# Routed experts: twelve row buffers for eight, empty rows written after the first loads, arrays added by quarters

## The chip, the core and the metric

One Trainium2 chip, of which the kernel uses one core. The metric is device time in microseconds of one execution; lower is better. Times are the median of several runs.

## What is computed

One decoder layer on x of 16 x 128 rows of 256 numbers: latent attention, a long convolution against a context, and a mixture of experts, each added to x. The change lies in the last one, in the reference:

```python
def _L0_ffn_ref(hidden_states, gate_w, w13, w2, sw13, sw2):
    ...
    scores = jax.nn.softmax(x @ gate_w.T, axis=-1)
    topk_w, topk_ids = lax.top_k(scores, TOP_K)
    topk_w = topk_w / (topk_w.sum(-1, keepdims=True) + 1e-20)
    ...
    def body(acc, ew):
        w13_e, w2_e, c_e = ew
        y = _swiglu(x, w13_e, w2_e)
        return (acc + c_e[:, None] * y, None)
    out, _ = lax.scan(body, jnp.zeros_like(x), (w13, w2, combine.T))
    out = out + _swiglu(x, sw13, sw2)
```

There are 2048 tokens of 256 numbers, 16 experts of width 176, of which each token uses 6, and a shared part of twice that width for every token.

## The kernel before

The program is written engine by engine: TensorE, VectorE, ScalarE, GpSimd and SyncE each run a list in program order and meet at semaphores. SyncE only issues DMAs: its queue (SP in the profile) holds row loads, stores and the writes of empty rows, in the order in which they are written. GpSimd issues the DMAs that need an address for each row or an addition.

The work has three stages. The first runs attention over 16 batches and splits all weights into high and low parts. The second runs over 16 tiles of 128 tokens: convolution, gate, the shared part, and the scatter. For each of a token's six experts, `scatter` (L639) writes the token's row of 273 numbers (256 normalized values, 16 gate weights, the token's number) into the expert's region of the tensor `routed_rows` in HBM, behind the rows that are there already. After the last tile, `make_table` and `read_table` work out the end of each expert's rows (`ends`) and where each block of 128 rows begins (`firsts`, `experts`).

The third, routed stage runs over 112 blocks of 128 rows: 96 for full blocks (`FULL`) and 16 for what is left of each expert. Behind an expert's last row, 128 empty rows are written (L515), so that its last block reads only rows that are set; the load of block 96 waits for all of these (`rows_padded`). `load_block` (L510) loads a block into one of `AHEAD` row buffers `x_blk`. TensorE turns it (L1538), multiplies it by the expert's two matrices (L1234 to L1236, then L1458 to L1462), with ScalarE and VectorE splitting and gating in between, and ScalarE evicts the result into one of four buffers `y_out` (`take_y`, L822). The engines are pipelined by hand: step s works on the first product of block s, the turning of the hidden values of s - 1, the second product of s - 2 and the turning of the rows of s + 2. Once in eight blocks each engine that needs them reads eight expert numbers or first rows into registers (`eight`, L402).

GpSimd adds a block's result to its tokens' rows in HBM (L662). Two adds to one array must not overlap, so three arrays (`ARRAYS`) take turns: the output, which holds the rest of the sum already, and two `routed_sum` arrays that were cleared at the start. An add waits for the last one to its array (`y_added`). Since the token numbers stand in the row buffer, the buffer is free only when the block's add has landed:

```python
if b >= AHEAD:
    sp.wait_ge(y_added[(b - AHEAD) % ARRAYS], ((b - AHEAD) // ARRAYS + 1) * 16)
if b == FULL:
    sp.wait_ge(rows_padded, 16 * E)
sp.dma_start(x_blk[b % AHEAD], xs[bass.ds(first, P), :]).then_inc(x_blk_loaded[b % AHEAD], 16)
```

At the end GpSimd adds the two `routed_sum` arrays (2048 x 256 numbers, 2 MB each) to the output, one DMA each (L667), the second after the first has landed (`out_summed`).

Of the kernel before, what the change touches and what calls it, by code (L numbers as in the profile page):

```python
# [11 lines left out]
ALU = mybir.AluOpType  # L12
# [9 lines left out]
E, I = 16, 176  # L22
# [22 lines left out]
TOKENS = B * S  # L45
# [4 lines left out]
NBLK = FULL + E  # L50
ARRAYS = 3
Y_BUFS = 4
DUMP = P
GATE_LINKS = 7
TABLE_LINKS = 12
AHEAD = 8


class Tile:
# [5 lines left out]
def fixed(n):  # L65
    return Tile(n, n % 2, n // 2)
# [6 lines left out]
def wait(eng, sem, value):  # L73

    if not isinstance(value, int) or value > 0:
        eng.wait_ge(sem, value)
# [21 lines left out]
def build(nc, x, ctx_t, lat_down, lat_gb, lat_up, w_o, toep, gate_w, w_up, w_dn, out):  # L98
    x2_dram = nc.dram_tensor("x2_scratch", (B * S, D), F32).ap()
    xs = nc.dram_tensor("routed_rows", (1 + ROWS, ROW), F32).ap()  # L100
    accs = [nc.dram_tensor(f"routed_sum{i}", (TOKENS + DUMP, D), F32).ap() for i in range(1, ARRAYS)]

    x2_heads = x2_dram.rearrange("(b h i) d -> h i b d", b=B, h=HS)
    out_heads = out[0:B].rearrange("b (h i) d -> h i b d", h=HS)
    out_rows = out.rearrange("b s d -> (b s) d")
# [3 lines left out]
    with ExitStack() as ctx:  # L109
# [6 lines left out]
        def sem(name):  # L116
            return ctx.enter_context(nc.semaphore(name))
# [71 lines left out]
        def carve(stage, cols):  # L189
            first = at[stage]  # L190
            at[stage] += cols
            assert at[stage] <= SCRATCH, (stage, at[stage])
            return scratch[:, first:first + cols]
# [36 lines left out]
        kv = [carve("b", DC * B * PAIRS), scratch[:, CARVED_A - DC * B * PAIRS:CARVED_A]]  # L230
        x_blk = [carve("c", ROW) for _ in range(AHEAD)]
        y_out = [carve("c", D) for _ in range(Y_BUFS)]

# [114 lines left out]
        ends_made = sem("ends_made")  # L348
# [15 lines left out]
        hb_lo_ready = sem("hb_lo_ready")  # L364
        downb_done = sem("downb_done")
        y_taken = sem("y_taken")
        out_summed = sem("out_summed")
        y_added = [sem(f"y_added{i}") for i in range(ARRAYS)]
        x_blk_loaded = [sem(f"x_blk_loaded{i}") for i in range(AHEAD)]

# [29 lines left out]
        def eight(eng, row, b, least, most):  # L400

            return nc.values_load_multi_w_load_instructions(  # L402
                row[0:1, b:min(b + 8, row.shape[1])], engines=[eng.engine], min_val=least, max_val=most,
                skip_runtime_bounds_check_because="experts and rows are held to their ranges by minima")[1]
        @block.sync
        def _(sp):
# [42 lines left out]
            for a in accs:  # L449
                rows_of = a.rearrange("(q p) c -> p q c", p=P)  # L450
                sp.dma_start(rows_of, pad_row[:, 0:D].unsqueeze(1).broadcast_to([P, (TOKENS + DUMP) // P, D])).then_inc(
                    rows_cleared, 16)
            sp.dma_start(out_rows[TOKENS:TOKENS + DUMP, :], pad_row[:, 0:D]).then_inc(rows_cleared, 16)
            with sp.Fori(1, B - 3) as b:
# [20 lines left out]
            def store_out(t):  # L475
                sp.wait_ge(out_made, t.n + 1)
                sp.dma_start(out_heads[t.n], out_sb).then_inc(out_stored, 16)
# [26 lines left out]
            def load_block(b, first):  # L504
# [4 lines that stand above are left out]
                    sp.wait_ge(rows_padded, 16 * E)  # L509
                sp.dma_start(x_blk[b % AHEAD], xs[bass.ds(first, P), :]).then_inc(x_blk_loaded[b % AHEAD], 16)  # L510

            sp.wait_ge(ends_made, 1)
            for e in range(0, E, 8):
                for end in eight(sp, ends, e, 1, 1 + ROWS - P):
                    sp.dma_start(xs[bass.ds(end, P), :], pad_row[:, :]).then_inc(rows_padded, 16)  # L515
            store_out(fixed(HS - 1))
            sp.wait_ge(spare_padded, 16)
            for i in range(2):
# [3 lines left out]
            for b in range(0, NBLK, 8):  # L522
                for i, first in enumerate(eight(sp, firsts, b, 1, 1 + ROWS - P)):
                    load_block(b + i, first)


        @block.gpsimd
        def _(pool):
            g = nc.gpsimd
# [128 lines left out]
            for b in range(NBLK):  # L658
                pool.wait_ge(y_taken, b + 1)
                wait(pool, y_added[b % ARRAYS], b // ARRAYS * 16)  # L660
                ids = x_blk[b % AHEAD][:, D + E:ROW].bitcast(U32)
                g.indirect_dma_start(targets[b % ARRAYS], bass.IndirectOffsetOnAxis(ap=ids, axis=0),  # L662
                                     y_out[b % Y_BUFS], None, compute_op=ALU.add).then_inc(y_added[b % ARRAYS], 16)
            pool.wait_ge(y_added[0], (NBLK + ARRAYS - 1) // ARRAYS * 16)
            for i in range(1, ARRAYS):
                pool.wait_ge(y_added[i], (NBLK + ARRAYS - 1 - i) // ARRAYS * 16)
                g.dma_start(out_rows[0:TOKENS, :], accs[i - 1][0:TOKENS, :], accum_op=ALU.add,  # L667
                            max_dma_last_dim=8192).then_inc(out_summed, 16)
                pool.wait_ge(out_summed, 16 * i)


        @block.scalar
        def _(act):
# [143 lines left out]
            def take_y(b):  # L817
                act.wait_ge(downb_done, b + 1)

                if b >= Y_BUFS:  # L820
                    act.wait_ge(y_added[(b - Y_BUFS) % ARRAYS], ((b - Y_BUFS) // ARRAYS + 1) * 16)
                a.copy(y_out[b % Y_BUFS], yb_b[b % 2][:, 0:D]).then_inc(y_taken, 1)  # L822

# [813 lines left out]
```

## Time and profile before

| | us |
|---|---|
| median of 3 runs | 771.55 (770.35 to 773.97) |
| the profiled execution's own time | 769.23 |
| its span, first to last instruction | 767.5 |
| attention and the tiles, up to the last scatter's issue | 464.5 |
| from there to the first row load's issue | 9.3 |
| from the first row load to the last eviction | 257.6 |
| from the last eviction to the end of the span | 36.1 |

The lower four rows part the span at 464.47, 473.78 and 731.36 us. The profile gives for each engine when it was busy, and for each idle time which engine or DMA ended it. The chain of waits follows the work back from the last instruction to what released it. A DMA's landing is counted from its issue.

### The profile page before, as it was taken

The page shows a single profiled execution, that of the slowest core. Times are in us where ns is not written, and L with a number is a line of the kernel's source. Part 1 is how long each engine was busy: PE and PEld are TensorE (multiplying, and loading weights), DVE is VectorE, ACT ScalarE, POOL GpSimd, SP SyncE. Part 2 cuts the span into 40 slices and gives each one's busy share as a digit, 9 for nine tenths or more (in the row PEclk, how much of TensorE's full clock was granted, in tenths as well). Part 3 has the DMA queues.
Part 4 walks back from the last instruction along what each step waited for, and adds up shares of the span by engine and source line. Part 5 has one row for each costly group of instructions (what it writes and reads, how often), then busy time and mean ns, then how long its engine had stood idle before and what let it go on. Part 6 is the DMA issues. An engine that isn't in the chain of part 4 may idle for free.

```text
span 767.5 us, 16120 instructions
## 1 busy us (share of the span) xinstructions
PE 658.9 (86%) x4614; PEld 594.6 (77%) x4614; DVE 506.0 (66%) x1568; ACT 378.9 (49%) x1056; POOL 417.1 (54%) x464
## 2 busy tenths in 40 slices
PE   3899999999985899999999983999999989999910
PEld 2788888888873788888888882998988988898900
DVE  3789989898865778787887861555555545555500
ACT  2677777777750243333343330555555545555500
POOL 6446454545410265656566562576776757677730
PEclk9999999999985999999999985999999999999965
DMA  3293222222220133333333239477777767777766
GB/s 106 77 308 98 81 80 89 76 90 79 88 60 28 56 106 114 104 116 103 117 107 110 80 109 211 68 126 117 126 123 124 125 102 127 115 121 126 115 112 137
DMA packets 67691, 83.57 MB, mean 109 GB/s; under 512 B 7856, under 2 KB 61744, under 8 KB 67120
## 3 DMA queue, kind: packets, MB, share of 16 engines
q0 software_dynamic: 21280, 32.31, 25.2%
q1 hardware_dynamic: 46352, 50.51, 22.9%
q8 instruction: 32, 0.52, 0.3%
q14 instruction: 27, 0.22, 0.1%
HBM read 43.53 MB, written 43.45 MB: 113 GB/s over the span
## 4 chain that ended last, share of the span: by engine, by line
PE 53%; DMA 17%; issue 9%; DVE 8%; POOL 7%; ACT 3%; SPq 0%; POOLq 0%; DVEq 0%; ACTq 0%
PE bank L1417 8%; PE bank L1408 5%; PE bank L1315 5%; DMA scratch<-routed_rows 5%; DMA out_x<-scratch 4%; DMA routed_sum<-scratch 4%; PE bank L1291 3%; PE bank L1329 2%; PE bank L1453 2%; PE bank L1235 2%; PE bank L1236 2%; PE bank L1234 2%; POOL routed_sum L662 2%; PE bank L1298 2%; PE bank L1261 2%
## 5 line engine op out<-in xcount | busy, mean ns | idle before, releaser
L662 POOL DMA_INDIRECT routed_sum<-scratch x74 | 115.3, 1558 | 50.5 <-ACT scratch L822 45.6
L639 POOL DMA_INDIRECT routed_rows<-scratch,slots x96 | 103.4, 1077 | 26.2 <-issue 26.2
L1082 DVE SCALAR_TENSOR_TENSOR scratch<-scratch,bank 128x176 f32<-128x176 f32 x112 | 44.6, 399 | 104.7 <-ACT scratch L805 104.7
L1234 PE MATMUL bank<-wu_hi,xT_hi 128*128 (+1 forms) x288 | 97.1, 337 | 3.0 <-DVE scratch L1084 1.4
L1235 PE MATMUL bank<-wu_lo,xT_hi 128*128 (+1 forms) x288 | 94.3, 327 | 0.0
L1236 PE MATMUL bank<-wu_hi,xT_lo 128*128 (+1 forms) x288 | 93.8, 326 | 0.0
L662 POOL DMA_INDIRECT out_x<-scratch x38 | 59.3, 1560 | 44.6 <-ACT scratch L822 41.9
L716 ACT ACTIVATE scratch<-bank,nmax 128x128 f32<-128x128 f32 x256 | 72.0, 391 | 18.1 <-DVE nmax L915 17.8
L805 ACT ACTIVATE scratch<-bank 128x176 f32<-128x176 f32 x112 | 35.7, 318 | 73.2 <-PE bank L1236 73.2
L1417 PEld LDWEIGHTS bank<-ident,scratch 128*128 128x128 f32 x576 | 68.1, 192 | 4.4 <-issue 0.3
L1417 PE MATMUL bank<-ident,scratch 128*128 128x128 f32 x576 | 69.5, 275 | 0.0
L1315 PEld LDWEIGHTS bank<-scratch 128*128 128x128 f32 x512 | 64.1, 193 | 2.0 <-issue 1.2
L1538 PE MATMUL bank<-ident,scratch 128*128 128x128 f32 x224 | 46.1, 289 | 21.3 <-DMA scratch<-routed_rows 20.7
L1408 PE MATMUL bank<-scratch 128*128 128x256 f32 (+1 forms) x192 | 62.4, 452 | 0.8 <-ACT lent_rest L768 0.7
L1315 PE MATMUL bank<-scratch 128*128 128x17 f32 x512 | 62.3, 254 | 1.0 <-DVE scratch L908 1.0
L1453 PE MATMUL bank<-ident,scratch 128*128 128x128 f32 x288 | 53.1, 275 | 9.7 <-DVE scratch L1081 9.5
L1234 PEld LDWEIGHTS bank<-wu_hi,xT_hi 128*128 128x128 f32 x288 | 55.3, 192 | 5.3 <-issue 5.3
L1206 DVE TENSOR_TENSOR xT_lo<-bank,xT_hi 128x256 fp32r<-128x256 f32 x112 | 46.4, 415 | 17.0 <-ACT xT_hi L814 16.8
L814 ACT CAST xT_hi<-bank 128x256 fp32r<-128x256 f32 x112 | 42.1, 376 | 27.6 <-PE bank L1538 26.7
L1235 PEld LDWEIGHTS bank<-wu_lo,xT_hi 128*128 128x128 f32 x288 | 55.4, 192 | 0.0
L1236 PEld LDWEIGHTS bank<-wu_hi,xT_lo 128*128 128x128 f32 x288 | 55.3, 192 | 0.0
L1458 PE MATMUL bank<-wd_hi,hT_hi 128*128 (+1 forms) x144 | 52.4, 364 | 2.4 <-DVE hT_lo L1095 2.2
(185 smaller groups left out, 1756.4 us busy)
## 6 DMA issues: line engine op xcount, KB each, us to landing
scratch<-routed_rows SPq DMA_DIRECT2D x112, 136.5 KB, 2.6
scratch<-in_w_up SPq DMA_DIRECT2D x16, 396.0 KB, 3.2
scratch<-in_w_dn SPq DMA_DIRECT2D x16, 288.0 KB, 3.8
routed_sum<-pad_row SPq DMA_DIRECT2D x2, 2176.0 KB, 12.0
scratch<-in_x SPq DMA_DIRECT2D x32, 128.0 KB, 2.1
out_x<-routed_sum POOLq DMA_DIRECT2D x2, 2048.0 KB, 12.6
scratch<-in_ctx_t SPq DMA_DIRECT2D x16, 192.0 KB, 2.5
routed_rows<-pad_row SPq DMA_DIRECT2D x17, 136.5 KB, 6.6
```

The lines of the kernel that those rows point to most:

```text
L639: g.indirect_dma_start(xs, bass.IndirectOffsetOnAxis(ap=slots[:, t.p * 8 + k:t.p * 8 + k + 1], axis=0), rows[t.p], None).then_inc(x_scatte ...
L662: g.indirect_dma_start(targets[b % ARRAYS], bass.IndirectOffsetOnAxis(ap=ids, axis=0), y_out[b % Y_BUFS], None, compute_op=ALU.add).then_i ...
L716: ins = a.activation(probs[:, (s % 8) * P:(s % 8 + 1) * P], score_b[r][:, (s % 4) * P:(s % 4 + 1) * P], ACT.Exp, bias=nmax[:, s:s + 1])
L1206: v.tensor_tensor(xT_lo[b % 2][:, :, :], xb_b[b % 2][:, 0:D].rearrange("p (c n) -> p c n", c=DC), xT_hi[b % 2][:, :, :].bitcast(F32), ALU. ...
L1234: mm(out_ap, s_hi, m_hi, start=first, stop=False, skip_group_check=True)
L1235: mm(out_ap, s_hi, m_lo, start=False, stop=False, skip_group_check=True)
L1236: return mm(out_ap, s_lo, m_hi, start=False, stop=last, skip_group_check=True)
L1315: ins = mm(pv_b[:, o:o + DH + 1], probsT[:, q:q + P], vals[:, h, :], start=True, stop=True)
L1408: ins = mm(conv_b[u % 2][:, 0:cols], toep_in[t.p][:, (lc - mc) * P:(lc - mc + 1) * P], kv[t.p][:, o:o + cols], start=(mc == 0), stop=(mc = ...
L1417: ins = mm(sums[:, lc * P:(lc + 1) * P], z[lc][:, s * GP:(s + 1) * GP], ident[:, :], start=(s == 0), stop=(s == SLOTS - 1), skip_group_che ...
L1453: ins = nc.tensor.transpose(dst[:, j * P:(j + 1) * P], src[:, j * P:(j + 1) * P], ident[:, :])
L1458: mm(dst, hi, wd_hi[:, cols], start=begin, stop=False, skip_group_check=True)
```

## The change

Three things change. `AHEAD` is 12, so the first twelve row loads go out without waiting and load b waits for the add of block b - 12. The 16 writes of empty rows no longer stand ahead of the last store of the second stage: eight follow the loads of blocks 0 to 7, and eight the loads of blocks 8 to 15. And each `routed_sum` array is added to the output in four DMAs of 512 rows, with a semaphore for each quarter: a quarter of the second array waits only for the same quarter of the first.

```diff
--- before.py
+++ after.py
@@ -50,10 +50,11 @@
 NBLK = FULL + E
 ARRAYS = 3
 Y_BUFS = 4
+PARTS = 4
 DUMP = P
 GATE_LINKS = 7
 TABLE_LINKS = 12
-AHEAD = 8
+AHEAD = 12
 
 
 class Tile:
@@ -364,7 +365,7 @@
         hb_lo_ready = sem("hb_lo_ready")
         downb_done = sem("downb_done")
         y_taken = sem("y_taken")
-        out_summed = sem("out_summed")
+        out_summed = [sem(f"out_summed{i}") for i in range(PARTS)]
         y_added = [sem(f"y_added{i}") for i in range(ARRAYS)]
         x_blk_loaded = [sem(f"x_blk_loaded{i}") for i in range(AHEAD)]
 
@@ -509,10 +510,10 @@
                     sp.wait_ge(rows_padded, 16 * E)
                 sp.dma_start(x_blk[b % AHEAD], xs[bass.ds(first, P), :]).then_inc(x_blk_loaded[b % AHEAD], 16)
 
-            sp.wait_ge(ends_made, 1)
-            for e in range(0, E, 8):
+            def pad_rows(e):
                 for end in eight(sp, ends, e, 1, 1 + ROWS - P):
                     sp.dma_start(xs[bass.ds(end, P), :], pad_row[:, :]).then_inc(rows_padded, 16)
+
             store_out(fixed(HS - 1))
             sp.wait_ge(spare_padded, 16)
             for i in range(2):
@@ -522,6 +523,9 @@
             for b in range(0, NBLK, 8):
                 for i, first in enumerate(eight(sp, firsts, b, 1, 1 + ROWS - P)):
                     load_block(b + i, first)
+                if b < E:
+                    sp.wait_ge(ends_made, 1)
+                    pad_rows(b)
 
 
         @block.gpsimd
@@ -662,11 +666,18 @@
                 g.indirect_dma_start(targets[b % ARRAYS], bass.IndirectOffsetOnAxis(ap=ids, axis=0),
                                      y_out[b % Y_BUFS], None, compute_op=ALU.add).then_inc(y_added[b % ARRAYS], 16)
             pool.wait_ge(y_added[0], (NBLK + ARRAYS - 1) // ARRAYS * 16)
+            def add_part(i, part):
+                rows_of = slice(part * TOKENS // PARTS, (part + 1) * TOKENS // PARTS)
+                g.dma_start(out_rows[rows_of, :], accs[i - 1][rows_of, :], accum_op=ALU.add,
+                            max_dma_last_dim=8192).then_inc(out_summed[part], 16)
+
             for i in range(1, ARRAYS):
                 pool.wait_ge(y_added[i], (NBLK + ARRAYS - 1 - i) // ARRAYS * 16)
-                g.dma_start(out_rows[0:TOKENS, :], accs[i - 1][0:TOKENS, :], accum_op=ALU.add,
-                            max_dma_last_dim=8192).then_inc(out_summed, 16)
-                pool.wait_ge(out_summed, 16 * i)
+                for part in range(PARTS):
+                    wait(pool, out_summed[part], 16 * (i - 1))
+                    add_part(i, part)
+            for part in range(PARTS):
+                pool.wait_ge(out_summed[part], 16 * (ARRAYS - 1))
 
 
         @block.scalar
```

On SP, at the entry of the routed stage, the last two of 16 writes of empty rows (L515) stood ahead of the last store (L477) and the first load (L510). Before:

```order
L515 ISA
L515 DMA routed_rows<-pad_row 128x273
L477 DMA out_x<-scratch 8x16x256 [waits out_made]
L402 TENSOR_LOAD firsts [waits table_vec,x_scattered1,table_made,x_scattered0,spare_padded]
L510 ISA
L510 DMA scratch<-routed_rows 128x273
```

And now:

```order
L464 DMA scratch<-x_scratch 128x1x256 [waits x3_made]
L478 DMA out_x<-scratch 8x16x256 [waits out_made] x4
L403 TENSOR_LOAD firsts [waits table_vec,x_scattered1,table_made,x_scattered0,spare_padded]
L511 ISA
L511 DMA scratch<-routed_rows 128x273
```

The store is followed at once by the read of the first block numbers and the loads; nothing of L515 stands ahead of them.

Further down the same queue, around the second eight empty rows, the change has first the load of block 15, then the read of `ends` and the first of these writes:

```order
L511 ISA [waits y_added0]
L511 DMA scratch<-routed_rows 128x273
L403 TENSOR_LOAD ends [waits ends_made]
L515 ISA
L515 DMA routed_rows<-pad_row 128x273
```

and behind the last of them the next block numbers and the load of block 16:

```order
L515 ISA
L515 DMA routed_rows<-pad_row 128x273
L403 TENSOR_LOAD firsts
L511 ISA [waits y_added1]
L511 DMA scratch<-routed_rows 128x273
```

Load 15 waits for the add of block 3, and load 16, which waits for that of block 4, stands behind eight writes of 136.5 KB.

On POOL, at the end of the program, the two whole sums (256 x 2048 numbers) before:

```order
L662 DMA routed_sum<-scratch 2176x256 [waits y_added2,y_taken]
L662 DMA out_x<-scratch 2176x256 [waits y_added0,y_taken]
L667 DMA out_x<-routed_sum 256x2048 [waits y_added1,y_added0]
L667 DMA out_x<-routed_sum 256x2048 [waits y_added2,out_summed]
L109 UNCONDITIONAL_BRANCH [waits out_summed]
```

And now:

```order
L666 DMA out_x<-scratch 2176x256 [waits y_added0,y_taken]
L671 DMA out_x<-routed_sum 64x2048 [waits y_added1,y_added0]
L671 DMA out_x<-routed_sum 64x2048 x3
L671 DMA out_x<-routed_sum 64x2048 [waits out_summed0,y_added2]
L671 DMA out_x<-routed_sum 64x2048 [waits out_summed1]
L671 DMA out_x<-routed_sum 64x2048 [waits out_summed2]
L671 DMA out_x<-routed_sum 64x2048 [waits out_summed3]
L110 UNCONDITIONAL_BRANCH [waits out_summed2,out_summed3,out_summed1,out_summed0]
```

The four quarters of the first array are issued in a row, and each of the second waits for its own.

## Rows read from the trace of the kernel before

**Rows 1.** Stages: length, busy us by engine (x instructions), clock, DMA busy share, GB/s.

```profile
core 0: us, PE busy (x) PEld busy (x) DVE busy (x) ACT busy (x) POOL busy (x), PEclk, DMA share, GB/s
...
455.00:473.00 18.00, 9.51 (x41) 8.29 (x40) 6.81 (x33) 2.12 (x4) 8.00 (x9) 0.59 0.90 199
...
477.00:732.00 255.00, 238.70 (x1680) 224.11 (x1678) 140.01 (x448) 142.89 (x448) 171.69 (x111) 0.98 0.73 117
...
739.00:752.00 13.00, 0.00 (x0) 0.00 (x0) 0.00 (x0) 0.00 (x0) 1.10 (x2) 0.50 0.82 161
752.00:767.50 15.50, 0.00 (x0) 0.00 (x0) 0.00 (x0) 0.00 (x0) 0.78 (x1) 0.50 0.69 135
```

**Rows 2.** Waits from 473 to 740 us: us in total, times, longest.

```profile
PEld bank L1538 <- DMA scratch<-routed_rows: 20.0, 34, 2.8
...
PEld bank L1234 <- issue: 5.3, 11, 1.1
```

**Rows 3.** Chain of waits, one lap of a row buffer: start us, us, what.

```profile
489.78 2.52 DMA scratch<-routed_rows
...
502.05 0.38 ACT scratch L822
...
502.70 4.17 DMA routed_sum<-scratch
507.02 3.01 DMA scratch<-routed_rows
```

**Rows 4.** Timeline of ACT, evictions: start us, us, operation [idle before <- its releaser].

```profile
484.60 0.37 ACT L822 COPY scratch<-bank 128x256 f32<-128x256 f32 x1 [0.16 <-PE bank L1462]
...
486.59 0.37 ACT L822 COPY scratch<-bank 128x256 f32<-128x256 f32 x1 [0.16 <-PE bank L1462]
...
495.46 0.37 ACT L822 COPY scratch<-bank 128x256 f32<-128x256 f32 x1 [0.16 <-PE bank L1462]
...
498.02 0.38 ACT L822 COPY scratch<-bank 128x256 f32<-128x256 f32 x1 [0.21 <-PE bank L1462]
...
725.39 0.37 ACT L822 COPY scratch<-bank 128x256 f32<-128x256 f32 x1 [0.22 <-PE bank L1462]
...
731.36 0.37 ACT L822 COPY scratch<-bank 128x256 f32<-128x256 f32 x1 [0.65 <-PE bank L1462]
```

**Rows 5.** Timeline of POOL, one add of the loop.

```profile
491.46 1.56 POOL L662 DMA_INDIRECT out_x<-scratch  x1 [0.30 <-issue]
```

**Rows 6.** Line L662, adds of the loop, from issue to landing.

```profile
DMA to landing us min/median/max: 3.6/3.9/5.8
```

**Rows 7.** Timeline of SP and of DVE at the entry of the routed stage.

```profile
459.12 9.79 SPq L515 DMA_DIRECT2D routed_rows<-pad_row  x16
468.96 0.67 SPq L477 DMA_DIRECT2D out_x<-scratch  x1
...
467.65 0.42 DVE L1100 TENSOR_TENSOR scratch<-bank,scratch 128x256 f32<-128x256 f32 x1 [2.60 <-PE bank L1462]
```

**Rows 8.** Chain of waits at that entry.

```profile
464.47 8.28 DMA routed_rows<-scratch,slots
472.89 0.70 SPq L402
473.78 2.73 DMA scratch<-routed_rows
```

**Rows 9.** Line L639, scatters of routed rows, from issue to landing.

```profile
DMA to landing us min/median/max: 2.5/2.8/5.4
```

**Rows 10.** Chain of waits at the end, the two sums.

```profile
738.97 12.62 DMA out_x<-routed_sum
...
751.87 0.90 POOL out_x L667
```

**Rows 11.** Line L510, row loads of blocks, from issue to landing.

```profile
DMA to landing us min/median/max: 2.1/2.6/5.2
```

**Rows 12.** Line L515, writes of empty rows, from issue to landing.

```profile
DMA to landing us min/median/max: 2.7/6.6/7.5
```

## The prediction

> **What bounds the kernel now.** I read the stages first [rows 1], then the waits of the routed stage [rows 2], then the chain of waits through it, then its entry and its end. The 455 us ahead of the routed stage are not touched by the change. The reader is to see three places. From 455 to 473 us the DMA engines are 0.90 busy while TensorE works half the time: this is the entry into the routed stage. From 477 to 732 us TensorE is busy 238.70 of 255 us at nearly full clock, and the DMA engines 0.73: this is the loop over 112 blocks. From 739 us to the end no engine computes, and the DMA engines are 0.82 and 0.69 busy: the two sums of arrays.
>
> In the loop TensorE is the bound, with one wait beside it: its weight loads stood 20.0 us, 34 times, for a block's rows [rows 2]. The chain shows why [rows 3]. A row load issued at 489.78 leads to the eviction at 502.05, that to an add issued at 502.70 which lands 4.17 us later, and only that lets the next load into the same buffer go out at 507.02. One lap of a buffer is 507.02 - 489.78 = 17.24 us, and with eight buffers it can serve a block every 17.24/8 = 2.16 us. The evictions show what TensorE does without a wait [rows 4]: 486.59 - 484.60 = 1.99 us a block, and 498.02 - 495.46 = 2.56 us where the engines read eight expert numbers, that is 0.57 us more once in eight blocks (11 waits for "issue", at L1234, in [rows 2], are these). So TensorE wants 1.99 + 0.57/8 = 2.06 us a block, less than the lap gives.
>
> **The change part by part.**
>
> *Twelve row buffers.* The same lap now serves a block every 17.24/12 = 1.44 us, and the slack of a load is 12 x 2.06 - 17.24 = 7.5 us. What is left is TensorE: the 112 evictions run from 484.60 to 731.36 [rows 4], 246.8 us for 111 intervals, 2.22 us each. Without a wait the last four take 5.97 us as they do now (725.39 to 731.36), the other 107 take 1.99 us, and 11 of them 0.57 us more: 212.9 + 6.0 + 6.3 = 225.2 us. This says 21.6 us less; the waits counted directly say 20.0. I take **-21 us**, and keep 20.0 and 21.6 as its ends. What comes next behind TensorE: GpSimd needs 1.56 us for an add and 0.30 us between two [rows 5], 1.86 us a block, under 2.06. Each of the three arrays takes its next add only when its last has landed; at the median of 3.9 us that allows a block every (3.9 + 0.3)/3 = 1.4 us, at the longest seen, 5.8 us [rows 6], every 2.03 us. All three stay under TensorE's 2.06 us, the last by little. The DMA engines have 0.73 x 255/112 = 1.66 us of work a block, so they would be 0.81 busy at 2.06.
>
> *Empty rows behind the first loads.* Now 16 writes of empty rows go out from 459.12, taking SyncE 9.79 us [rows 7], and they share the DMA engines with the last scatters: the scatter issued at 464.47 lands 8.28 us later [rows 8] where the median of its line is 2.8 us [rows 9]. SyncE's queue holds behind them the store of the last output tile (468.96), the wait for that scatter, the read of the first block numbers (472.89) and the first load (473.78). Without them the scatter lands at 464.47 + 2.8 = 467.3 us, and the store is held by VectorE alone, which ends its tile at 467.65 + 0.42 = 468.1 [rows 7]. From there: 0.7 us for the store's issue, 0.1, then 473.78 - 472.89 = 0.9 us to the first load, so 469.8 instead of 473.78: **-4.0 us**. If the scatter still took the longest of its line, 5.4 us [rows 9], the load would go out at 470.9 and the gain be 2.9.
>
> The empty rows are not gone. Eight now follow load 7 and eight follow load 15. The first eight stand ahead of loads 8 to 11 only, which have some 16 us in hand (eight blocks at 2.06), and no add is under way yet: nothing. The second eight stand ahead of load 16, in SyncE's queue and on the DMA engines. SyncE needs 9.79/2 = 4.9 us to issue them. Their transfer I bound from the entry: 16 of them and the scatters beside them took from 459.12 to 472.75 at most (464.47 + 8.28), 13.6 us, so eight take some 6.5 us with the engines nearly to themselves; load 16 is then about 6.5 us late, under its slack of 7.5: nothing. With half of the engines they take 13 us, 13 - 7.5 = 5.5 us of stall. The loop leaves a fifth of the engines free and the queues share; the first case is the nearer, since each array has at most one add under way. I take **+1 us**, ends 0 and 5.5.
>
> *Arrays by quarters.* Now one sum is issued at 738.97 and lands 12.62 us later, and the second starts when it has landed, at 751.87 [rows 10]. In 13 us the DMA engines are busy 0.82 x 13 = 10.7 us [rows 1], so 12.62 - 10.7 = 1.9 us is start and completion. With quarters four DMAs are issued in a row, and the first quarter of the second array is released when the first quarter has landed, about 1.9 + 10.7/4 = 4.6 us on, while 8 us of work still wait. The engines then never run dry: one start instead of two, and no 0.28 us between. **-2.2 us**. Issuing eight instead of two costs GpSimd at most 0.9 us each (the one at 751.87), beside transfers of 2.7 us: hidden.
>
> Against this part stands a rule. Rows show 12.62 us for 2 MB, of which 1.9 us is no transfer. The Trainium skill, DMA: Bandwidth & Descriptors, in "Anatomy of one DMA" puts a fixed cost of about 2 us on each DMA issued by GpSimd, and in "Rules for kernel authors" asks for 1 MiB or more in one for best bandwidth; the 1.9 us agrees with the first. By its figure, laid in a row, eight DMAs would pay 16 us where two pay 4 (an estimate from that page), and my sum would be 12 us worse instead of 2.2 better in this part. I go by the rows, in which only the wait for a whole array keeps the second DMA from being queued behind the first; the other way is the second rival below.
>
> **Sum.** -21 - 4.0 + 1 - 2.2 = -26.2 us. The profiled execution took 769.23 us (span 767.5), so 743.0. It stands 2.3 us under the median of the three runs shown (771.55); with that, **745.3 us, say 745**.
>
> **The rivals.**
>
> 1. *Empty rows starve the loads.* The second eight get only what the loop leaves: 0.27 of the engines, 6.5/0.27 = 24 us, less 7.5 of slack: 16.5 us of stall in place of 1. For: the 8.28 us scatter shows what such writes do to others. Against: they would have to come last at every engine. 745 + 15.5 = 761.
> 2. *Every quarter pays its fixed part.* Eight times 0.28 + 1.9 + 2.7 = 39 us, where now it is 0.28 + 2 x 12.62 = 25.5: 13.5 us more, 15.7 over my sum: 761. For: now the second sum waits for the first, and nothing in this profile shows two such DMAs queued. Against: only a quarter's own predecessor is waited for.
> 3. *Half of the waits for rows stay.* The late loads are then due not to the lap but to the DMA engines, with landings of up to 5.2 us for a load against 2.6 [rows 11]. With 7.5 us of slack that should not show. 745 + 10.5 = 755.5, say 756.
> 4. *The adds become the bound, and it is slower.* With more transfers in flight an add lands later, and each array waits for its own. The loop then takes (landing + 0.3)/3 a block. The gains at entry and end, less the 1 us, are 5.2 us; the loop eats them at 2.223 + 5.2/111 = 2.27 us a block, that is from a landing of 6.5 us on. At the 7.5 us that empty rows took at worst [rows 12] it is 2.6 us a block, 111 x 2.6 - 246.8 = 41.8 us more, less 5.2: 771.55 + 36.6 = 808. For: only 0.7 us lies between 5.8 and 6.5. Against: as many bytes a block as now, and 3.9 us is the median.
>
> **How the numbers follow.** My forecast 0.79, the rivals 0.06, 0.05, 0.07 and 0.03 in this order. The forecast's own ends are 745 - 0.6 - 1 = 743 (the loop at 21.6, the empty rows at nothing) and 745 + 1 + 1.1 + 4.5 = 752 (the loop at 20.0, the entry at 2.9, the empty rows at 5.5); the runs shown scatter by 1.2 us below and 2.4 above their median, and the tail may gain a little more if eight DMAs keep the engines fuller. I put the low end at 738 and the high end at 757, which takes in rival 3 and leaves out 1, 2 and 4, 0.14 in all. A measurement of this kernel tells about 0.5%, 3.9 us, from no change. The forecast and rivals 1 to 3 all lie over 10 us below 771.55, which makes 0.97; 0.02 of it I give to no change, for two of them at once. So faster 0.95, same 0.02, slower 0.03.
>
> **What would show it.** Right: the first row load at about 469.8 us; the wait of TensorE's weight loads for rows from 20 down to a few us; evictions 1.99 us apart almost throughout and some 226 us from the first to the last; the last scatter landing in about 3 us; the end, from the first sum's issue to the last landing, about 23.3 us in place of 25.5. Wrong: adds that land in over 6 us, with GpSimd waiting on them (rival 4); a gap of TensorE around block 16 (rival 1); idle DMA engines between the quarters (rival 2); waits for rows spread over the loop although loads are issued long before (rival 3).

## The result and the profile after

The changed kernel takes 737.61 us (median of 4 runs, 735.70 to 738.66), the kernel before in the same session 772.76 (4 runs, 770.35 to 774.56). The ratio is 0.952, with a 95% interval of 0.949 to 0.956: 4.8% faster. The direction was forecast, but the gain is 35.2 us where 26.2 were forecast, and the time lies 0.4 us below the low end of the range (738).

The profiled execution took 735.70 us, its span is 734.0 (before: 769.23 and 767.5). The span is 33.5 us shorter. Parted at the same events as before, in us:

| | forecast | measured, and from what |
|---|---|---|
| first row load goes out earlier | -4.0 | -3.9 (469.92 instead of 473.78) |
| first load to first eviction | 0 | +0.5 (11.3 instead of 10.8) |
| first to last eviction | -21 + 1 | -26.4 (220.4 instead of 246.8) |
| last eviction to the first sum's issue | 0 | -1.3 (6.3 instead of 7.6) |
| from there to the end of the span | -2.2 | -2.5 (26.1 instead of 28.5) |
| sum | -26.2 | -33.5 |

Two rows carry the miss: the loop, by 6.4 us, and the step from the last eviction to the first sum, by 1.3.

The stages after, by the same columns as [rows 1]:

```profile
core 0: us, PE busy (x) PEld busy (x) DVE busy (x) ACT busy (x) POOL busy (x), PEclk, DMA share, GB/s
453.00:470.00 17.00, 8.64 (x46) 7.03 (x46) 7.53 (x37) 3.93 (x7) 9.69 (x10) 0.77 0.32 108
474.00:703.00 229.00, 227.11 (x1676) 222.83 (x1676) 138.39 (x447) 138.97 (x446) 171.74 (x111) 0.99 0.85 139
708.00:721.00 13.00, 0.00 (x0) 0.00 (x0) 0.00 (x0) 0.00 (x0) 5.67 (x8) 0.50 0.89 182
721.00:734.00 13.00, 0.00 (x0) 0.00 (x0) 0.00 (x0) 0.00 (x0) 0.67 (x1) 0.50 0.68 141
```

At the entry the DMA engines fell from 0.90 busy to 0.32. In the loop TensorE is busy 227.11 of 229 us, where it was 238.70 of 255, and the DMA engines rose from 0.73 to 0.85 busy. The loop is bound by TensorE alone.

The waits of TensorE's weight loads in the loop, 474 to 703 us, answer to [rows 2]:

```profile
PEld bank L1245 <- issue: 1.6, 4, 1.0
...
PEld bank L1549 <- DMA scratch<-routed_rows: 0.3, 1, 0.3
```

The wait for rows (L1549 here, L1538 before) went from 20.0 us in 34 waits to 0.3 in one, as forecast. But the wait for "issue" (for nothing that the profile shows) at the first product went too, from 5.3 us in 11 waits to 1.6 in 4; 1.0 us on either side is the first read, ahead of the first eviction, so between the evictions it is 4.3 us in 10 waits before and 0.6 in 3 now. The forecast had kept that one.

SyncE's DMAs at the entry, beside [rows 7] and [rows 8]:

```profile
456.56 11.69 SPq L478 DMA_DIRECT2D out_x<-scratch  x2
469.92 3.98 SPq L511 DMA_DIRECT2D scratch<-routed_rows  x8
474.64 3.99 SPq L515 DMA_DIRECT2D routed_rows<-pad_row  x8
479.59 13.28 SPq L511 DMA_DIRECT2D scratch<-routed_rows  x8
493.61 4.42 SPq L515 DMA_DIRECT2D routed_rows<-pad_row  x8
499.23 9.49 SPq L511 DMA_DIRECT2D scratch<-routed_rows  x7
```

The store is the last DMA ahead of the first load, which goes out at 469.92 (forecast: 469.8). The second eight empty rows end at 498.0, and load 16 follows at 499.23. What leads to the first load is VectorE's last output, which ends at 467.62, then the store, then the read of the first block numbers:

```profile
467.64 0.60 SPq L478
468.46 1.26 SPq L403
```

The chain of waits at the end, beside [rows 10]:

```profile
703.81 3.83 DMA out_x<-scratch
707.64 0.29 issue
707.93 2.54 POOL out_x L671 x3
710.47 0.02 issue
710.48 10.12 DMA out_x<-routed_sum
720.61 0.28 issue
720.89 0.78 POOL out_x L671
```

The first four quarters are issued in a row from 707.93 on, and each of the others when its own quarter of the first array has landed, the last at 720.89. The DMA engines are fully busy (share 1.03 to 1.06 in windows of 3 us) from 712 to 727 us, across the change of array; in the kernel before they stand idle between the two (0.01 from 751 to 753 us).

### The profile page after: what moved, and what is told of

The parts are those of the page before. It is cut to its first block, busy times and chain, and to the rows that moved or that the text cites. A ratio compares the mean times of both kernels' runs of the same rounds, so it can differ in the third digit from the quotient of the medians.

```text
span 734.0 us, 16128 instructions
## 1 busy us (share of the span) xinstructions
PE 645.9 (88%) x4614; PEld 591.4 (81%) x4614; DVE 506.7 (69%) x1568; ACT 375.7 (51%) x1056; POOL 421.1 (57%) x470
## 4 chain that ended last, share of the span: by engine, by line
PE 71%; DVE 9%; DMA 6%; POOL 5%; issue 5%; ACT 3%; SPq 0%; POOLq 0%; DVEq 0%; ACTq 0%
PE bank L1428 7%; PE bank L1245 5%; PE bank L1246 5%; PE bank L1247 5%; PE bank L1326 5%; PE bank L1464 5%; PE bank L1419 4%; PE bank L1302 4%; PE bank L1549 3%; PE bank L1340 3%; PE bank L1469 2%; DMA routed_rows<-scratch,slots 2%; PE bank L1272 2%; PE bank L1470 2%; PE bank L1471 2%
## 5 line engine op out<-in xcount | busy, mean ns | idle before, releaser
L643 POOL DMA_INDIRECT routed_rows<-scratch,slots x96 | 103.9, 1082 | 26.2 <-issue 26.2
L1428 PEld LDWEIGHTS bank<-ident,scratch 128*128 128x128 f32 x576 | 68.1, 192 | 4.2
L1428 PE MATMUL bank<-ident,scratch 128*128 128x128 f32 x576 | 69.5, 275 | 0.0
L1464 PE MATMUL bank<-ident,scratch 128*128 128x128 f32 x288 | 53.8, 278 | 9.8 <-DVE scratch L1092 9.6
L833 ACT COPY scratch<-bank 128x256 f32<-128x256 f32 x112 | 42.1, 376 | 19.3 <-PE bank L1473 18.4
L1464 PEld LDWEIGHTS bank<-ident,scratch 128*128 128x128 f32 x288 | 38.4, 142 | 16.1 <-DVE scratch L1092 13.4
## 6 DMA issues: line engine op xcount, KB each, us to landing
scratch<-routed_rows SPq DMA_DIRECT2D x112, 136.5 KB, 2.6
routed_rows<-pad_row SPq DMA_DIRECT2D x17, 136.5 KB, 3.8
```

Of the source, the lines that this page charges most:

```text
L643: g.indirect_dma_start(xs, bass.IndirectOffsetOnAxis(ap=slots[:, t.p * 8 + k:t.p * 8 + k + 1], axis=0), rows[t.p], None).then_inc(x_scatte ...
L1428: ins = mm(sums[:, lc * P:(lc + 1) * P], z[lc][:, s * GP:(s + 1) * GP], ident[:, :], start=(s == 0), stop=(s == SLOTS - 1), skip_group_che ...
L1464: ins = nc.tensor.transpose(dst[:, j * P:(j + 1) * P], src[:, j * P:(j + 1) * P], ident[:, :])
```

## The experiments

After the result, the theory was that the reads of expert numbers, charged with 6.3 us in the loop, cost TensorE next to nothing as soon as its sequencer (the part that takes instructions and hands them to the array) no longer stands at a wait for rows. Ratios are to the kernel before, run in the same session.

**Each part alone.** Buffers (`AHEAD = 12` in the kernel before):

> Twelve buffers alone, the empty rows and the whole sums as before. My theory after the result: the loop gained 26.4 us, not 21, because the reads of expert numbers cost TensorE nothing any more once its sequencer does not stand at a row load; so about 26 us less than before, some 746, evictions from first to last about 220 us, and waits of TensorE's weight loads for 'issue' at the first product under 2 us. Rival: the reads still cost 6 us and the rest of the gain came from the empty rows' new place; then 21 us less, some 751, and about 225 us from first to last eviction.

745.25 us, ratio 0.970 (0.964 to 0.975). The evictions' line, with first and last start at its end:

```profile
L822 ACT COPY scratch<-bank x112: 372/373/378, 484.4 to 704.9; 128x256 f32<-128x256 f32 x112
```

The loop is 220.5 us, the change's own 220.4. So the whole gain of the loop, and the part of it that was not forecast, come from the buffers and not from the place of the empty rows. Waits for "issue" at the first product are 1.2 us in 3 (0.4 in 2 between the evictions).

Empty rows (the new order in SyncE's queue, eight buffers, whole sums):

> The empty rows moved alone, eight buffers, whole sums. The first load goes out at about 470 us instead of 473.8, 3.9 us earlier. Theory: with eight buffers a load has no slack, so the second eight writes, ahead of load 16, are paid in the loop, by some 3 to 6 us; sum about 0, between 769 and 774. Rival: they hide here too, and it is 3.9 us faster, 768 to 769.

771.57 us, ratio 1.004 (1.001 to 1.008): no faster, if anything slower by a few us. The stages around block 12 show what it pays:

```profile
500.00:506.00 6.00, 5.58 (x38) 4.81 (x36) 3.19 (x12) 3.55 (x11) 4.16 (x4) 1.00 0.89 170
506.00:512.00 6.00, 0.00 (x0) 0.00 (x0) 0.86 (x3) 0.08 (x1) 0.74 (x1) 0.67 0.97 199
512.00:516.00 4.00, 3.87 (x16) 3.80 (x17) 0.42 (x1) 1.06 (x3) 1.43 (x1) 0.50 0.25 77
```

TensorE stands still from 506 to 512 us while the DMA engines carry the second eight writes, and then works at half clock (0.50, that is 1.2 GHz) for a while. The wait for rows there is 6.7 us. Evictions there start at 504.53, 513.92 and 517.60 us, two intervals that are 9.1 us longer than two of 1.99. The loop grew from 246.8 to 253.8 us, and what was won at the entry is gone. The order of SyncE's queue is worth something only with the buffers.

Quarters:

> The sums by quarters alone, eight buffers, empty rows as before. Theory: from the first sum's issue to the last landing 22.5 us instead of 25.5, the end of the program otherwise as before: 2.5 to 3 us less, some 769.5. Rival: every quarter pays 1.9 us for itself, 39 us instead of 25.5: some 786.

764.33 us, ratio 0.993 (0.990 to 0.996): 4 us less by the medians and 6 by the ratio, more than expected. In the profile, the step from the last eviction to the end of the span is 32.5 us instead of 36.1. Of these 3.6 us, 1.3 lie ahead of the first sum, as in the change.

The three parts alone make 3.0 + 0.7 - 0.4 = 3.3%, the whole 4.8%. With twelve buffers the empty rows win their 3.9 us (0.5%) instead of costing 0.4%, which makes 4.2. The rest is no more than sessions differ by: the parts ran beside a kernel before of 768.53 us, the change beside one of 772.76, and over all sessions its median goes from 764.68 to 773.33.

**How many buffers.** Nine alone, then ten with the rest of the change:

```diff
-AHEAD = 8
+AHEAD = 9
```

> Nine buffers alone, everything else as before. Theory (the lap sets the loop): a lap without an exposed read is about 16.7 us, over nine buffers 1.86 us a block, under TensorE's 1.99, so one buffer more is enough for most of the gain: loop 221 to 228 us, 19 to 26 us less than before. Rival (loads late for other reasons, so that each buffer helps a little): a quarter of the gain, about 6 us, loop 240 us.

747.24 us, ratio 0.969 (0.963 to 0.975), evictions from 489.0 to 710.4, a loop of 221.4 us. One buffer more than eight gives all but 1 us of what four more give. That is what the lap says, by which 17.24/1.99 = 8.7 buffers are needed.

> The whole change, but ten buffers. A lap of 17.24 us over ten buffers is 1.72 us a block, under TensorE's 1.99, with 10 x 1.99 - 17.24 = 2.7 us of slack. Theory: the gain of the loop is kept but for what the second eight empty rows cost without the larger slack: 738 to 744. Rival: the gain needs loads that are far ahead: 745 or more, with waits for rows in the loop.

740.67 us, ratio 0.961 (0.956 to 0.966). The loop is 226.1 us, and the 5.7 us over the change lie in one place:

```profile
504.82 0.38 ACT L833 COPY scratch<-bank 128x256 f32<-128x256 f32 x1 [0.16 <-PE bank L1473]
...
511.00 0.37 ACT L833 COPY scratch<-bank 128x256 f32<-128x256 f32 x1 [0.24 <-PE bank L1473]
...
514.54 0.37 ACT L833 COPY scratch<-bank 128x256 f32<-128x256 f32 x1 [0.69 <-PE bank L1473]
```

Two intervals of 6.2 and 3.5 us stand among intervals of 2.0: the second eight writes again, with a wait for rows of 4.2 us. The rival of the starved loads is real, and it is decided by the buffers: some 9 us with eight, 5.7 with ten, under 0.5 with twelve.

**What a read of expert numbers costs.** First, more of them: TensorE reads once in four blocks, four numbers each,

```diff
-                    if cur % 8 == 0:
-                        expert.extend(eight(pe, experts, cur, 0, E - 1) if cur < FULL else ...
+                    if cur % 4 == 0:
+                        expert.extend(eight(pe, experts, cur, 0, E - 1, 4) if cur < FULL else ...
```

> The change, but TensorE reads four expert numbers once in four blocks instead of eight in eight: 24 reads instead of 12. Theory (a read is hidden as long as the sequencer is ahead of the array): the loop from first to last eviction stays at 220 to 222 us, the time within 2 us of the change's own. Rival (a read costs TensorE 0.57 us wherever it stands): 12 more of them, 6 to 7 us longer, 227 us.

> The kernel before with the same 24 reads. Theory: here the sequencer stands at a row load in most blocks and has no lead after it, so each further read stands in the open and lengthens the lap: 3 to 6 us longer than the kernel before, the loop 250 to 253 us instead of 246.8. Rival (the reads are hidden in the waits for rows): no difference.

In the change: 734.78 us, ratio 0.956, loop 219.2 us. In the kernel before: 767.35 us, ratio 0.998 (0.994 to 1.002), loop 243.9 us, no slower, where 3 to 6 us were expected. But a read of four took 0.33 us at the median and one of eight 0.59, so there was hardly more reading. In the change it tells more: none of the intervals in which four numbers are read is longer than 2.00 us, where with reads of eight they are 1.98 to 2.28, together 1.5 us more than 11 of 1.99. A short read hides whole, a long one all but 0.14 us. The next two read eight numbers once in four blocks and use four:

> The change with the same 24 reads of full size. Theory: hidden by the sequencer's lead, loop 220 to 223 us, within 3 us of the change. Rival (0.57 us each wherever they stand): 6 to 7 us more than the change, loop 227 us.

> The kernel before, TensorE reading eight numbers once in four blocks and using four of them: 24 reads of full size. The run with 24 small reads showed that a read's time goes by its numbers (0.33 us for four, 0.59 for eight), so that it put hardly more reading into the loop than before. Theory: in the kernel before, reads stand in the open and lengthen the lap; 12 more of 0.59 us, 4 to 7 us longer than the kernel before. Rival (they hide in the waits for rows): within 1 us of it.

In the change: 737.25 us, ratio 0.956 (0.949 to 0.963), loop 222.0 us: 12 more reads cost 1.5 us, 0.13 each and not 0.57. In the kernel before: ratio 1.002 (0.998 to 1.007), no difference. Its waits from 480 to 730 us:

```profile
PEld bank L1538 <- DMA scratch<-routed_rows: 16.9, 33, 1.7
...
PEld bank L1234 <- issue: 8.3, 20, 0.8
```

In the same stretch the kernel before has 20.0 us in 34 waits for rows and 4.3 us in 10 for "issue". So "issue" grew by 4.0 us and the waits for rows shrank by 3.1; the loop is 247.5 us, 0.7 more. The theory's half on the kernel before failed here: there the reads take time, but mostly time in which the next rows were still on their way.

The other way round, one read in all:

> The kernel before, in which TensorE and VectorE read expert numbers once and use the first for every full block: the full blocks are computed with one expert's weights, and the instructions that worked out addresses from the numbers fall away as well. Theory: the 5.3 us of waits for 'issue' at the first product vanish and the lap gets shorter by about 0.6 us: 5 to 10 us faster than the kernel before, with the waits for rows still there. Rival (what a read takes, the wait for rows gives back): no difference.

767.38 us, ratio 0.991 (0.986 to 0.995), that is 4 to 11 us less by the interval, as expected; no wait for "issue" at the first product is left, and 20.8 us of waits for rows. The loop of the trace is 240.3 us, but two kernels with the loop of before (the kernel before and the one with quarters alone) have loops of 246.8 and 243.3 us, so with eight buffers one trace can't settle it. And the edit takes away the instructions that worked out addresses from the numbers, along with the reads. Beside the doubled reads, which cost nothing that the runs show, this leaves open what a read is worth in the kernel before.

With twelve buffers loops repeat within 0.3 us (220.3 to 220.6 in five kernels with the same reads), and the question can be asked there: take the sequencer's lead away just ahead of a read, and, as a control, where there is none.

```diff
+                    if cur % 8 == 0 and 0 < cur < FULL:
+                        pe.wait_ge(downb_done, cur - 2)
                     if cur % 8 == 0:
                         expert.extend(eight(pe, experts, cur, 0, E - 1) if cur < FULL else ...
```

(the control has `cur % 8 == 4 and cur < FULL` in the added lines)

> The change, but ahead of 11 of the 12 reads TensorE's sequencer waits until the last product of the step before is done, so that a read begins with nothing left for the array. Theory (a read costs time only where the sequencer has no lead): each read and the refill behind it now stand in the open, 0.9 to 1.3 us each: loop 230 to 235 us instead of 220.4, and at least 6 us more than the same wait without a read. Rival (reads got cheap for another reason): the same time as the wait alone.

> The control: the same wait in 12 steps where no numbers are read. It prices the lost lead without a read: 0.2 to 0.6 us each, loop 223 to 228 us.

With the reads 747.32 us (0.978, 0.972 to 0.983), the control 740.58 (0.968, 0.963 to 0.973). Evictions around two reads:

```profile
490.82 0.37 ACT L833 COPY scratch<-bank 128x256 f32<-128x256 f32 x1 [0.16 <-PE bank L1473]
...
493.98 0.37 ACT L833 COPY scratch<-bank 128x256 f32<-128x256 f32 x1 [0.16 <-PE bank L1473]
...
507.90 0.37 ACT L833 COPY scratch<-bank 128x256 f32<-128x256 f32 x1 [0.16 <-PE bank L1473]
...
511.17 0.37 ACT L833 COPY scratch<-bank 128x256 f32<-128x256 f32 x1 [0.16 <-PE bank L1473]
```

An interval with a read is 3.12 to 3.27 us instead of 1.99, at each of 11 reads, and the loop is 231.7 us. In the control such an interval is 2.40, the loop 225.5. A read without a lead costs about 1.17 - 0.41 = 0.76 us; with the lead, 0.14. This shows the cause in the change: the reads are cheap there because the sequencer is ahead of the array.

**The end.** Quarters one at a time:

```diff
                     add_part(i, part)
+                    pool.wait_ge(out_summed[part], 16 * i)
```

> The change, but GpSimd waits for each quarter's landing before it issues the next: what eight such DMAs cost when none is queued behind another. By 0.3 + 1.9 + 2.7 each, 39 us from the first issue to the last landing, where the change takes 22.5: 16 to 17 us longer than the change, some 754. If the fixed part is smaller for a quarter than for a whole array, less: 745 to 750.

759.85 us, 22 us over the change and not 16 to 17. In the trace it takes 56.0 us from the last eviction to the end of the span, in the change 32.4. The landings of the line:

```profile
DMA to landing us min/median/max: 5.1/5.4/5.6
```

A quarter alone takes 5.4 us. Its bytes take an estimated 2.7 by the 10.7 us of a whole array [rows 1], or 3.2 by this run's own busy share (0.56 of 46 us for eight), so 2.2 to 2.7 us of it is no transfer, and it is overlap that makes quarters pay. The Trainium skill, DMA: Bandwidth & Descriptors, in "Anatomy of one DMA" has a fixed part of about 2 us for each DMA from GpSimd; this trace agrees roughly, with its 2.2 to 2.7. The Trainium skill, DMA: Bandwidth & Descriptors, in "Rules for kernel authors" asks for 1 MiB or more in one DMA, which speaks for whole arrays. Where each DMA waits for the one before, the runs agree (36.1 us from the last eviction to the end with whole arrays, 56.0 with quarters); queued, the quarters are faster (32.4).

Halves, and after them eighths together with single empty rows:

> The change with the sums in halves. The sums: first half issued, second half behind it, 23 us from the first issue to the last landing. The first sum starts after the last add's landing by something between the 1.9 us of a whole array and the 0.3 to 0.4 us of a quarter, if the delay goes by the size of the DMA: 0.5 to 1.2 us. If the delay had to do with the order of the waits, as with a quarter. Time within 2 us of the change.

735.18 us, ratio 0.961 (0.956 to 0.966). Its chain at the end:

```profile
706.03 3.65 DMA out_x<-scratch
709.68 0.29 issue
709.97 0.93 POOL out_x L671
```

The last add lands and 0.29 us later the first sum is issued, as with quarters. With the whole array (here the kernel with twelve buffers alone) the chain names no landing:

```profile
707.17 1.56 POOL out_x L662
708.73 3.78 issue
712.51 0.01 POOLq L666
712.53 12.78 DMA out_x<-routed_sum
```

From the last add's issue to the first sum's it takes 5.36 us here and in the kernel before, 5.4 to 5.5 in the other kernels with whole sums, and 3.9 to 4.1 us in every kernel with a split sum. So the 1.3 us go with splitting at all and not with the size of a part. What holds a whole sum back, the profile does not name.

> The change with two things further: the empty rows one by one behind every second load from block 17 to 47, none in a row of eight, and the sums in eighths. Theory: no stall is left in the loop, 219.5 us or less; the first sum starts within 0.4 us of the last add's landing, and eight and eight DMAs of 0.26 MB keep the engines as full as four and four: the end within 1 us of the change's 32.4. In all 0 to 1.5 us faster than the change, 734 to 737.6. Rival (DMAs of 0.26 MB pay their fixed part): the end 5 us longer or more.

The lines that now write the empty rows, one behind every second load:

```diff
+                    if pads and i % 2:
+                        sp.dma_start(xs[bass.ds(pads[i // 2], P), :], pad_row[:, :]).then_inc(rows_padded, 16)
```

738.24 us, ratio 0.958 (0.951 to 0.965), no better than the change: the loop is 220.5 us, and from the last eviction to the end of the span it takes 34.4 us, 2 more than with quarters; both were expected lower. Nothing tried here beats the change beyond the scatter of the runs.

## Why the prediction missed

*The bound and the lap were right.* Eight buffers were just too few, the waits for rows vanished with more, and nine were enough.

*The step that failed is a term of the loop's sum:* "11 of them 0.57 us more", 6.3 us, which made 225.2 us of the loop without waits. The 0.57 us were read off one interval of the kernel before [rows 4]. They are no accident of that one: all eleven such intervals there are 2.46 to 2.98 us. What failed was to take the 0.57 us for a cost of the read itself and to carry it into a kernel without the waits for rows; the prediction gives no reason for that. The loop came out at 220.4 us; 107 x 1.99 + 5.97 is 218.9, so reads and empty rows together cost 1.5 us, where the sum had 6.3 and 1. These 5.8 us, and the 0.6 by which the prediction took 21 and not its own 21.6, are the loop's miss of 6.4. Where the read stands against the array's work shows why. In the change, the sequencer reads from 489.9 to 490.7 us, and the weight loads go on meanwhile:

```profile
489.75 0.30 PEld L1464 LDWEIGHTS bank<-ident,scratch 128*128 128x128 f32 x2
490.02 0.25 PEld L1549 LDWEIGHTS bank<-ident,scratch 128*128 128x128 f32 x2
490.24 0.19 PEld L1469 LDWEIGHTS bank<-wd_hi,hT_hi 128*128 128x128 f32 x1
...
490.70 0.19 PEld L1473 LDWEIGHTS bank<-wd_rest,hT_lo 128*128 128x128 f32 x1
490.99 0.19 PEld L1245 LDWEIGHTS bank<-wu_hi,xT_hi 128*128 128x128 f32 x1
```

The read itself is one row of its line, with duration and start:

```profile
L403 PEldq TENSOR_LOAD <-experts x1: 786/786/786, 489.9 to 489.9; - x1
```

The weight loads given out before the read last until 490.89 us, 1.0 us from its start, and cover its 0.79. In the kernel before, the weight loads had waited 0.85 us for rows in the step before (until 492.33). When the sequencer came to the read at 494.8, the loads given out lasted only until 495.21, 0.4 us, against a read of 0.605, and the first product waited:

```profile
495.67 0.19 PEld L1234 LDWEIGHTS bank<-wu_hi,xT_hi 128*128 128x128 f32 x1 [0.46 <-issue]
```

A cost that is seen next to a wait can be the wait's doing. The drained runs show this for the change; for the kernel before, removing and doubling reads did not settle what they cost there.

*The entry was right in its path*, -3.9 against -4.0, and lucky in the last tenths: VectorE's last output ended 0.45 us earlier than the 468.07 taken over from before, and from the start of the read to the load it took 1.46 us and not 0.89. The profile names no landing of the last scatter; that read waits for it and began at 468.46, so it came at most 4.0 us after its issue. *The empty rows in the loop* were put at 1 us; with the reads they make 1.5 in all, and buffers alone has the same loop within 0.1 us, so they cost next to nothing. From 492 to 510 us the DMA engines are fully busy (share 1.00), and TensorE does not notice (17.98 of 18 us busy). Rival 1's stall is nothing here, but no fancy: with ten buffers it is 5.7 us.

*The sums were right* (-2.5 against -2.2), with the idle time of the DMA engines between the two arrays gone as argued. Their start is the second step that failed: it was put at nothing without a reason. The 1.3 us between the last add and the first sum were there to be read in the trace of before, in the line ahead of [rows 10]: 5.24 us of "issue" behind the last add, where an add lands in 3.9 us at the median [rows 6]:

```profile
733.72 5.24 issue
```

*The rivals.* Quarters that pay for themselves: no, they overlap; made to wait they cost 22 us. Waits for rows that stay: no, 0.3 us are left. Adds as the bound: no; the median landing is 4.0 us. The longest is 7.6, beyond the 6.5 at which that rival began, but only while the empty rows pass (from 512 us on none takes over 5.2), and the slack carries it.

*The range* was too narrow at the low end: it let the loop's term move by 0.6 us towards a gain, since 20.0 and 21.6 were taken as its two ends. Both were counted with the reads in place, so neither bounded the case without them, which is 6.3 us further on.

## What to carry to other kernels

Where an engine's stall is removed, ask what else that stall made dear. Here reads of registers, which the sequencer itself carries out, cost 0.14 us where it ran ahead of the array and 0.76 where a wait had just taken its lead. Price a ring of buffers by its lap, the time of one buffer's round over their number: here nine were enough for it. A burst from elsewhere in the same queue asks for more: ten still paid 5.7 us for one, twelve next to nothing, and eleven were not tried. Long transfers at the end gained from being split because the second could be queued behind the first; made to wait for each other, the parts cost 22 us.

## What was not expected of the hardware

A read of eight numbers into TensorE's registers took 0.59 us in the kernel before (median of 12) and 0.78 in the change; one of four took 0.33 and 0.36 (medians of 24). The Trainium skill, DMA: Bandwidth & Descriptors, in "Latency and other measured facts" has a floor of about 600 ns for such a read; the eight agree, the four do not, and here the measurement decides. So the read became longer in the change while its cost to the loop fell. Busier DMA engines alone do not make it longer: with the lead drained just before it, a read took 0.59 us with the DMA engines 0.78 busy in the loop, in the control 0.84 at 0.80, and with single empty rows 0.65 at 0.86. No run here shows why.

A whole-array sum is issued 1.3 us later behind the last add than any part of one, halves included. No run here shows why.
